# A latent attention whose queries, scores and outputs become three rounded products

### What does this kernel compute?

```python
q_hk = (hidden_q @ Wq.T).reshape(b, s, H, K)
q_big = jnp.einsum('bshk,hkq->bshq', q_hk, w_kc_q)
q_r = jnp.einsum('bshq,hqr->bhsr', q_big, W_qr)
k_r = jnp.einsum('bld,hdr->bhlr', kv_rope, W_kr)
scores = jnp.einsum('bhsr,bhlr->bhsl', q_r, k_r)
attn = jax.nn.softmax(scores, axis=-1)
ctx_c = jnp.einsum('bhsl,bld->bhsd', attn, kv_rope)
ctx_lat = jnp.einsum('bhsd,hkd->bshk', ctx_c, w_kc_kv)
out = ctx_lat.reshape(b, s, H * K) @ Wo.T
```

### What was edited?

Latent queries, scores and outputs are each computed as three products of rounded float32 (`F32R`) operands: low by high, high by low, high by high. Each operand gets a rounded copy and a rest: the tokens, the keys `KVT`, the queries, the mixed context, `WC` and `WE`. The rounded copies of the first four come from ScalarE and the rests from VectorE; GpSimd splits the two weights, `WC` during stage D and `WE` at the start of stage E. The mixes of two pairs are done together in every second turn, and the output product is added up in bank 6 after each such group, instead of in the second half of the next batch's turns. ScalarE rounds the mixed context at the head of an even turn, ahead of that turn's exponentials, where the kernel before moved it behind them. The ring of turned probabilities grows from 4 to 8 slots. The layer norm's pieces and the split of the first expert's weights move to other turns. The core of the diff (allocations, semaphores and the renumbered norm steps are left out):

```diff
             def latent_queries(b, m, b_):
 
                 if m == 0:
+                    pe.wait_ge(wc_split, 1)
                     pe.wait_ge(xt_ready, 8 + 2 * (b // 2 + 1))
                 ps = claim(b_, (qc_done, 8 * b + m + 1))
-                for c in range(2):
-                    last = pe.matmul(ps[:, 0:S], WC[:, c, m * P:(m + 1) * P], XT[:, c, b * S:(b + 1) * S],
-                                     start=(c == 0), stop=(c == 1))
+                p, o = b // 2, b % 2 * S
+                products = [(w_, x_, c) for c in range(2) for w_, x_ in
+                            ((wc_lo, x_hi[p]), (wc_hi, x_lo[p]), (wc_hi, x_hi[p]))]
+                for i, (w_, x_, c) in enumerate(products):
+                    last = pe.matmul(ps[:, 0:S], w_[:, c, m * P:(m + 1) * P], x_[:, c, o:o + S],
+                                     start=(i == 0), stop=(i == 5))
                 last.then_inc(qc_ps, 1)
 
...
             def stage_e():
 
 
-                pe.wait_ge(fo_cs, 4)
-                pe.wait_ge(fo_es, 4)
                 pe.wait_ge(kvt_done, 2)
 
                 def scores(m):
@@ -761,13 +770,15 @@
                     b, i = m // (MH // 2), m % (MH // 2)
                     pe.wait_ge(qc_done, 8 * b + i + 1)
                     ps = [claim((2 * m + u) % 3, (e_exp, 2 * m + u + 1)) for u in range(2)]
+                    products = ((qc_lo, kvt_hi), (qc_hi, KVT), (qc_hi, kvt_hi))
                     for s in range(2):
-                        for u in range(2):
-                            q = 64 * u
-                            last = pe.matmul(ps[u][:, s * S:(s + 1) * S], qc[b % 2][q:q + 64, i, s * P:(s + 1) * P],
-                                             KVT[q:q + 64, b * S:(b + 1) * S], start=True, stop=True)
-                            if s == 1:
-                                last.then_inc(e_s, 1)
+                        for j, (q_, k_) in enumerate(products):
+                            for u in range(2):
+                                q = 64 * u
+                                last = pe.matmul(ps[u][:, s * S:(s + 1) * S], q_[q:q + 64, i, s * P:(s + 1) * P],
+                                                 k_[q:q + 64, b * S:(b + 1) * S], start=(j == 0), stop=(j == 2))
+                                if s == 1 and j == 2:
+                                    last.then_inc(e_s, 1)
 
                 def turn(m):
                     for u in range(2):
...
-                def mix(m):
-
-                    b = m // (MH // 2)
-                    if m % 2 == 0:
-                        claim(5, (e_ctx, m // 2 + 1))
-                    pe.wait_ge(e_ev, 2 * m + 2)
-                    for lt in range(2):
-                        for u in range(2):
-                            last = pe.matmul(bank[5][64 * u:64 * u + 64, (m % 2) * S:(m % 2 + 1) * S],
-                                             KVR[:, 2 * b + lt, 0, :], pte[:, (2 * m + u) % 4, lt * S:(lt + 1) * S],
-                                             start=(lt == 0), stop=(lt == 1))
+                def mix(g):
+
+                    b, ring = g // 4, pte1 if g % 2 else pte0
+                    claim(5, (e_ctx, g + 1))
+                    pe.wait_ge(e_ev, 4 * g + 4)
+                    for m in range(2):
+                        for lt in range(2):
+                            for u in range(2):
+                                last = pe.matmul(bank[5][64 * u:64 * u + 64, m * S:(m + 1) * S], KVR[:, 2 * b + lt, 0, :],
+                                                 ring[:, 2 * m + u, lt * S:(lt + 1) * S], start=(lt == 0), stop=(lt == 1))
                     last.then_inc(e_av, 1)
 
-                def out_piece(b, piece):
-                    if piece == 0:
-                        pe.wait_ge(e_ctx, 4 * (b + 1))
-                    project_piece(4, b, piece, lambda k, s: ctx_lat_t[:, b % 2, k, s * P:(s + 1) * P],
-                                  lambda k: WE[:, k, :], 8)
+                def out_pairs(g):
+
+                    b, i = g // 4, g % 4
+                    if g == 0:
+                        pe.wait_ge(we_split, 1)
+                    if i == 0:
+                        claim(6, (r_done, 4 * TILES + 2 * b + 2))
+                    pe.wait_ge(e_ctx, g + 1)
+                    products = ((ctx_lo, we_hi), (ctx_hi, we_lo), (ctx_hi, we_hi))
+                    for s in range(2):
+                        for m in range(2):
+                            for j, (c_, w_) in enumerate(products):
+                                last = pe.matmul(bank[6][:, s * D:(s + 1) * D], c_[:, g % 2, m, s * P:(s + 1) * P],
+                                                 w_[:, 2 * i + m, :], start=(i == 0 and s == 0 and m == 0 and j == 0),
+                                                 stop=(i == 3 and m == 1 and j == 2), skip_group_check=True)
+                        if i == 3:
+                            last.then_inc(y_ready, 1)
+                    pe.sem_inc(e_out, 1)
 
                 pairs = MH * B // 2
                 scores(0)
@@ -809,17 +832,16 @@
                         latent_queries(b + 1, i, 7)
                     if 1 <= k < pairs + 1:
                         turn(k - 1)
-                    if i >= 4 and 1 <= b < B:
-                        out_piece(b - 1, i - 4)
-                    if k >= 2:
-                        mix(k - 2)
+                    if k >= 4 and k % 2 == 0:
+                        out_pairs((k - 4) // 2)
+                    if k >= 3 and k % 2:
+                        mix((k - 3) // 2)
                     if k in (2, 3):
                         norm_transposes(3, 1, (k - 2,), (6, 6))
-                    if k == 3 * MH // 2 + 3:
-                        norm_transposes(4, 0)
+                    if k in (28, 29):
+                        norm_transposes(4, 0, (k - 28,), (7, 7))
                 gate(0)
-                for piece in range(4):
-                    out_piece(B - 1, piece)
+                out_pairs(2 * B * MH // 8 - 1)
 
 
...
-                act.wait_ge(qc_ps, 8 * b + m + 1)
-                copy(qc[b % 2][:, m, :], bank[b_][:, 0:S]).then_inc(qc_done, 1)
+                n = 8 * b + m
+                act.wait_ge(qc_ps, n + 1)
+                if n >= 8:
+                    act.wait_ge(e_s, 2 * (n - 8) + 2)
+                copy(qc_hi[:, n % 8, :], bank[b_][:, 0:S]).then_inc(qc_round, 1)
 
             def stage_e():
-                for k in range(MH * B // 2 + 4):
+                for k in range(MH * B // 2 + 2):
+                    if k >= 4 and k % 2 == 0:
+                        g = (k - 4) // 2
+                        act.wait_ge(e_av, g + 1)
+                        if g >= 2:
+                            act.wait_ge(e_out, g - 1)
+                        copy(ctx_hi[:, g % 2, :, :], bank[5][:].rearrange("p (a n) -> p a n", a=2)).then_inc(e_round, 1)
                     if k < MH * B // 2:
                         for n in (2 * k, 2 * k + 1):
                             act.wait_ge(e_max, n + 1)
@@ -1106,21 +1140,16 @@
                     b, i = (k - 1) // (MH // 2), (k - 1) % (MH // 2)
                     if k and b + 1 < B:
                         latent_queries(b + 1, i, 7)
-                    m = k - 3
-                    if 0 <= m < MH * B // 2 and m % 2:
-                        g = m // 2
-                        act.wait_ge(e_av, m + 1)
-                        if g >= 8:
-                            act.wait_ge(y_ready, 4 * TILES + 2 * (g // 4 - 1))
-                        copy(ctx_lat_t[:, g // 4 % 2, 2 * (g % 4):2 * (g % 4) + 2, :],
-                             bank[5][:].rearrange("p (a n) -> p a n", a=2)).then_inc(e_ctx, 1)
                     if k in (3, 4):
                         norm_moves(3, 1, (k - 3,), (6, 6))
                     if k == MH // 2 + 2:
                         act.wait_ge(y_ready, 4 * TILES)
                         expert_weights(0)
-                    if k == 3 * MH // 2 + 4:
-                        norm_moves(4, 0)
+                    if k in (29, 30):
+                        norm_moves(4, 0, (k - 29,), (7, 7))
+                act.wait_ge(e_av, MH // 2 * B // 2)
+                act.wait_ge(e_out, MH // 2 * B // 2 - 2)
+                copy(ctx_hi[:, 1, :, :], bank[5][:].rearrange("p (a n) -> p a n", a=2)).then_inc(e_round, 1)
                 expert_weights(1)
 
             def expert_weights(e):
...
+            def latent_rest(p, c, b_):
+                dve.wait_ge(e_x_hi, 2 * p + c + 1)
+                dve.tensor_tensor(x_lo[p][:, c, :], bank[b_][:], x_hi[p][:, c, :].bitcast(F32), ALU.subtract)\
+                   .then_inc(xt_ready, 1)
+
+            def context_rest():
+                for p in range(NPAIR):
+                    dve.wait_ge(kvt_round, p + 1)
+                    t = slice(p * PT, (p + 1) * PT)
+                    dve.tensor_tensor(KVT[:, t], bank[6 + p][:], kvt_hi[:, t].bitcast(F32), ALU.subtract)\
+                       .then_inc(kvt_done, 1)
+
```

(116 more changed lines are left out.)

### What does the profiler show before the change?

The page is one execution under the profiler, slowest core; times in us unless marked ns, Lnnn a source line. Parts: engine busy times, 40 slices in busy tenths (PEclk is TensorE's granted clock), DMA queues, the critical chain, the costliest instruction groups (busy, mean ns, idle before and its releaser), DMA issues.

```text
span 735.2 us, 12751 instructions
## 1 busy us (share of the span) xinstructions
PE 645.0 (88%) x4118; PEld 488.0 (66%) x4118; DVE 475.6 (65%) x1478; ACT 395.9 (54%) x1176; POOL 266.7 (36%) x434
## 2 busy tenths in 40 slices
PE   6877789999977988788876779999999999999993
PEld 3455557878755864556654556677767888888882
DVE  2666988786787555878872366646576376554446
ACT  2513768787663335888974346645546264433220
POOL 0033876565552000445652234543344221112101
PEclk9979899999998999999987999999999999999997
DMA  8600034030030004000000000010000101100001
GB/s 227 222 1 0 2 76 141 1 101 2 1 143 1 1 1 172 1 2 1 2 1 1 1 1 1 1 45 0 1 1 1 44 1 44 44 1 1 1 0 57
DMA packets 7541, 24.77 MB, mean 34 GB/s; under 512 B 2125, under 2 KB 3085, under 8 KB 6861
## 3 DMA queue, kind: packets, MB, share of 16 engines
q1 hardware_dynamic: 7477, 23.97, 10.1%
HBM read 22.92 MB, written 1.05 MB: 33 GB/s over the span
## 4 chain that ended last, share of the span: by engine, by line
PE 69%; DVE 16%; ACT 8%; issue 6%; DMA 1%; POOL 1%; DVEq 0%; POOLq 0%; SPq 0%; ACTq 0%
PE bank L847 11%; PE bank L342 10%; PE bank L860 5%; PE bank L372 5%; PE bank L748 5%; PE bank L767 4%; PE bank L791 4%; PE bank L500 3%; PE bank L550 3%; ACT A L1076 3%; PE bank L476 2%; DVE stat L1226 2%; PE bank L393 2%; DVE A L1331 2%; PE bank L620 1%
## 5 line engine op out<-in xcount | busy, mean ns | idle before, releaser
L342 PE MATMUL bank<-ident,A 128*128 128x128 f32 x864 | 124.3, 282 | 23.1 <-POOL A L1715 7.6
L342 PEld LDWEIGHTS bank<-ident,A 128*128 128x128 f32 x864 | 99.9, 145 | 45.8 <-issue 19.9
L1715 POOL TENSOR_SCALAR A<-A 128x256 f32<-128x256 f32 x128 | 83.9, 668 | 62.2 <-DVE A L1322 61.6
L1102 ACT ACTIVATE A<-bank,A 128x256 f32<-128x256 f32 x128 | 59.0, 475 | 55.4 <-DVE A L1537 55.4
L1742 POOL TENSOR_SCALAR A<-A,sum_d 128x128 f32<-128x128 f32 (+1 forms) x128 | 57.8, 472 | 80.7 <-DVE sum_d L1500 80.6
L1742 POOL TENSOR_SCALAR A<-A 128x256 f32<-128x256 f32 x128 | 59.8, 482 | 67.3 <-DVE A L1531 67.1
L1537 DVE TENSOR_REDUCE A<-bank 128x2 f32<-128x512 f32 x64 | 43.1, 680 | 44.7 <-PE bank L767 44.7
L847 PE MATMUL bank<-RF 128*128 128x512 f32 x288 | 67.9, 391 | 0.0
L1692 POOL TENSOR_SCALAR veps<-mean_var 128x4 f32<-128x4 f32 x12 | 3.7, 311 | 171.8 <-DVE mean_var L1229 171.7
L961 ACT ACTIVATE A<-A 128x256 f32<-128x256 f32 x128 | 63.4, 499 | 0.9 <-DVE A L1331 0.9
L949 ACT ACTIVATE A<-bank 128x512 f32<-128x512 f32 x64 | 38.0, 595 | 44.6 <-PE bank L477 37.4
(11 more groups left out here) (170 smaller groups left out, 1410.5 us busy)
## 6 DMA issues: line engine op xcount, KB each, us to landing
MW<-moe_dram SPq DMA_DIRECT2D x8, 768.0 KB, 4.4
MW<-ffn_dram SPq DMA_DIRECT2D x3, 768.0 KB, 18.0
MW<-m_q_dram SPq DMA_DIRECT2D x2, 1024.0 KB, 7.4
MW<-m_o_dram SPq DMA_DIRECT2D x1, 2048.0 KB, 7.9
MW<-m_kcq_dram SPq DMA_DIRECT2D x2, 768.0 KB, 6.9
XT<-x_t_dram SPq DMA_DIRECT2D x2, 512.0 KB, 5.3
X<-x_dram SPq DMA_DIRECT2D x1, 1024.0 KB, 15.2
out_dram<-X SPq DMA_DIRECT2D x2, 512.0 KB, 2.6
```

The source lines that it names most:

```text
L342: return pe.transpose(dst, src, ident[:])
L1102: last = act.activation(pe_[:, n % 6, s * S:(s + 1) * S], bank[n % 3][:, s * S:(s + 1) * S], ACT.Exp, bias=nmax_e[:, n % 6, s:s + 1], accu ...
L1715: last = pool.tensor_scalar(w, w, sum_b[:, n % 4, s:s + 1], 1.0, ALU.mult, ALU.mult)
```

### How long did it take before?

| What | Value |
|---|---|
| median of 3 runs | 736.52 us |
| the profiled execution's own time | 737.26 us |
| its span in the trace | 735.2 us |
| TensorE matmul busy | 645.0 us (88%) |
| VectorE, ScalarE, GpSimd busy | 475.6, 395.9, 266.7 us |
| chain of waits, share on TensorE | 69% |
| mean granted TensorE clock | 0.953 of full speed |
| TensorE busy from 459 to 493 us (inside stage E) | 34.00 of 34.00 us |
| TensorE busy from 395 to 427 us (end of stage D) | 22.66 of 32.00 us, granted clock 0.89 |

### Did it help?

The kernel now needs 5.1% more time.

The changed kernel takes 774.92 us (median of 4 runs, 772.87 to 776.73) where the kernel before takes 738.33 us beside it. The ratio is 1.051, with a 95% interval of 1.048 to 1.054: slower by about 5%.

A forecast was written before the change was run, and what follows sets the result against it. TensorE was taken to bound stage E before, with waits after each double mix added by the change. 736.5 + 32 (turns 4 to 31) + 3 (splits, rests) - 3 (tail) - 3 (paired scores) = 766 us, range 748 to 782.

The forecast's parts named there:

- The cause it named: Stage E: mixes end an odd turn, and ScalarE copies the context for 0.60 us before its exponentials, so TensorE waits.
- idle for 1.7 us after each double mix: Stage E: next scores need a bank freed by two exponentials; TensorE idles about 0.1 + 0.6 + 1.0 = 1.7 us.
- the latent query would start 3.4 us after the mix: Stage E: the next latent query waits for four exponentials, ScalarE's copy and VectorE's rest, until 3.4 us after the mix.
- Turns 4 to 31 were put at 154 us: Stage E: ten doubles with latent queries and four of the last batch, 154 us against 122 before, 32 us more.
- scores that pair up: Stage E: 64-row score matmuls might pair up better than the trace before shows, giving back perhaps 3 us.
- 11.5 and 9.7: Stage E: predicted us for two turns, 11.5 with latent queries and 9.7 without, waits included.
- The 1.3: Stage E: twelve score matmuls instead of four take some 1.3 us at the earlier 64-row pace and gain nothing.
- 3 us for the splits and rests: End of stage D and start of stage E: making splits and rests adds some 3 us.
- The tail: End of the kernel's outputs: a shorter tail gives back about 3 us.
- the way to 725 us: Strongest opposite case, no chance given: 64-row matmuls overlap in pairs, wait hidden, two turns about 8.3 us, kernel near 725.

### Why was the prediction right, and where it was off?

The forecast was 766 us in a range of 748 to 782, slower; measured were 774.9 us. (A turn below is one pass of the loop over the 32 pairs of heads in stage E, the cross attention; stage D is the self attention before it.) The cause it named is the main cause of the measured outcome: in every second turn the mixed context is split, by ScalarE's rounded copy and VectorE's rest, between the double mix and the work that TensorE needs next. Of turns 4 to 31 TensorE was idle for 29.4 us, all of it in these two waits (22.9 us for ScalarE's exponentials, 6.5 for the rest of the query), where it had been idle for 0.8. The number that shows it: with ScalarE's copy of the context moved behind the exponentials and VectorE's rest moved behind the moves and the query's rest, and all three-product arithmetic kept, the changed kernel took 736.6 us, 0.999 of the kernel before.

- That TensorE would stand idle for 1.7 us after each double mix, until a context copy and two exponentials are done, was right: the trace shows 1.70 us. The kernel before with only its context copy moved to the head of the turn took 763.3 us, with the same 1.70 us in its trace.
- That the latent query would start 3.4 us after the mix was nearly right (3.26 us). The reason given, ScalarE's list and the query's rest behind it, was half of it. VectorE's list held the same query back by itself, as the context's rest and two bank moves came first. With ScalarE's copy moved alone the kernel still took 771.9 us, and TensorE waited 2.05 us for VectorE at that place; with VectorE's order changed alone it took 774.4 us. Two waits of nearly equal length ran side by side, and taking away either one gave 3 us or nothing.
- Turns 4 to 31 were put at 154 us, less perhaps 3 for scores that pair up, and took 156.4, by errors that offset each other. At full clock two turns took 11.1 us with latent queries and 8.9 without, not 11.5 and 9.7: twelve score matmuls took 0.91 us and not 1.3, while six for a latent query took 0.9 and not 0.7. By that estimate the turns would have taken 7 us less than 154. (The 1.3 does not follow from the 0.50 us that the trace before shows for four 64-row matmuls of stage D, which gives 1.5 for twelve; the 0.44 us from their start to the start of the next group gives 1.3.) The fall of the clock was left out, and it took back more than that: the granted clock of these turns was 0.93 on average, eight transposes took 1.91 us in one turn and 1.03 in the next, and the longer doubles took 12.7 us. That these offset was luck.
- The term that was mis-sized: 3 us for the splits and rests at the end of stage D and the start of stage E. The trace shows 8, of which 6 are ahead of the first scores. There the granted clock was 0.68 where it had been 0.87, a pair of latent queries took 2.93 us where the kernel before took 1.99, and TensorE waited 0.45 us longer before a pair, for VectorE's rest of a query. Why the clock stays low there was not isolated. The tail gave back 1.9 us, not 3.
- The gain from cheaper products was real and was spent. With the order mended, turns 4 to 31 take 118.4 us instead of 122.7 and the tail 9.2 instead of 12.9. The slower start of stage E, 10 us later at turn 4 in the trace of that run, takes that back. So the way to 725 us, with the waits hidden and two turns at 8.3 us, was not reached either: two turns took 8.67 us and the kernel 736.6.

The Trainium skill bears on two of these steps. "PSUM — Partial Sum Buffer", section "Engine vs sequencer instructions", says that the queues of ScalarE, VectorE and GpSimd are strict FIFO. The traces agree: with ScalarE's copy moved alone, the query's rounded copy was finished at 493.83 us, yet VectorE took up its rest only at 497.00, behind three instructions, the first of which had waited for the mix and its copy. "FP8 and Floating Point Precision", section "TensorE Precision Notes", puts true FP32 at four passes through the array. The trace agrees roughly: a 256-column float32 matmul of the outputs took 0.43 us (1.73 for four) and a rounded one 0.118 (1.42 for twelve), 3.7 to one, which fits if a rounded matmul is one pass; three rounded products cost 0.82 of one float32 product here.

### What carries over to other kernels?

When a result is handed over at the end of one engine's turn, look in each other engine's list for what comes behind the instruction that waits for it: if that is what the first engine needs next, it has a wait built in, however cheap the instruction is. Check all such lists before moving anything, since two of equal length hide each other: moving either alone was worth 3 us or nothing here, and both together 38. Here the rounded copy and the rest gave their gain on TensorE only when both were placed behind the work that frees the next banks.

### What did the runs show of the hardware?

Twelve rounded matmuls of 64 rows and 256 columns, alternating between the two halves of the rows, took 0.91 us at full clock, 0.076 us each. Full-height ones of the same width took 0.118 us. Within such a group the pairs look like this in the changed kernel:

```profile
525.97 0.28 PE L778 MATMUL bank<-KVT,R 64*128 64x256 f32 x2
526.09 0.28 PE L778 MATMUL bank<-RF,R 64*128 64x256 f32 x2
```

One pair starts 0.12 us after the other, which is the time of one full-height matmul. So inside a group two matmuls of 64 rows pass in the time of one, and only the first pair costs more (0.22 us to the next). The four that took 0.50 us in stage D, 0.125 each, fit this as a first pair and one more: the twelve take 0.98 us to their last end, which is 0.50 and four times 0.12.

Waits of 1.7 and 0.6 us in every second turn were enough for the granted clock to fall to its lower level again and again: two turns took alternately about 11.1 us (mixes at 504.69 and 515.76, granted clock 1.00) and 12.7 us (515.76 and 528.43, granted clock 0.86), and the longer ones hold the slow transposes. With both waits gone the granted clock of the same turns was 1.00.
